# Another stage order on four engines in the attention stage of a ViT block with capped top-1 experts

### Which function is being tuned?

```python
h = patches(x) @ W_tok.T + b_tok                       # (64, 196, 256)
h = h + ssm(layernorm(h))                              # a scan along the 196 patches, two products
n = layernorm(h)
# attention: for each of the 196 patches, over the 64 images; 4 heads of 64
qkv = n @ in_proj_w.T + in_proj_b
attn = softmax(q k^T / 8)
y1 = ln(n + (attn @ v) @ out_proj_w.T + out_proj_b) * g1 + be1
# capped top-1 mixture: 8 experts, capacity S / 8 each
gates = softmax(y1 @ wg); idx = argmax(gates)
loc = rank of the row among the rows of its expert; keep = loc < S // 8
y = (y1_e @ w1_e + b1_e) @ w2_e + b2_e                 # no function between the two products
out = where(keep, gate * y, 0)
return h + ln(y1 + out) * g2 + be2
```

### Which lines change?

The lists of stage functions of stage B are put in another order on ScalarE, GpSimd, VectorE and TensorE. No function changes, nor any tile. Taken around the loop, TensorE's order stays as it was: its list is turned so that a step begins at `turn_e` and ends with `turn_x` and `project`, which moves only where the matmuls of `late_fold`, placed between the last steps, fall.

- VectorE, from `softmax` on: before `softmax, place, o_lo, gates, normalise, logits, shift, top_logit, x_lo, expert, gate_sum, residual, scaled`; after `softmax, place, o_lo, normalise, shift, logits, x_lo, gates, gate_sum, residual, top_logit, scaled, expert`.
- ScalarE, from `exps` on: before `exps, q_out, k_out, x_hi, v_out, z_norm, xg_out, e_log, et_out, squares, o_hi`; after `exps, k_out, q_out, x_hi, z_norm, v_out, xg_out, et_out, squares, e_log, o_hi`.
- GpSimd: before `send, centre, y1, rstd, count`; after `centre, send, rstd, y1, count`.

```diff
@@ -1054,10 +1054,10 @@
                     A(xh[:], b_2, ACT.Copy).then_inc(Q["x2hi"], 1)
 
                 def step(k):
-                    for m, stage in ((k.back(4), squares), (k.back(3), o_hi), (k.back(2), exps),
-                                     (k.back(1), lambda m: qk_out(m, "q_ps", q, 0, "q_out")),
-                                     (k.back(1), lambda m: qk_out(m, "k_ps", kk, FT, "k_out")), (k, x_hi), (k.back(1), v_out),
-                                     (k.back(4), z_norm), (k.back(1), xg_out), (k.back(4), e_log), (k.back(2), et_out)):
+                    for m, stage in ((k.back(2), exps), (k.back(1), lambda m: qk_out(m, "k_ps", kk, FT, "k_out")),
+                                     (k.back(1), lambda m: qk_out(m, "q_ps", q, 0, "q_out")), (k, x_hi),
+                                     (k.back(4), z_norm), (k.back(1), v_out), (k.back(1), xg_out), (k.back(2), et_out),
+                                     (k.back(3), squares), (k.back(4), e_log), (k.back(2), o_hi)):
                         if m.valid(NG):
                             stage(m)
 
@@ -1129,7 +1129,8 @@
                                              rows[:, p, s, :], None).then_inc(scattered[p], 16)
 
                 def step(k):
-                    for m, stage in ((k.back(2), send), (k, centre), (k.back(1), y1), (k, rstd), (k.back(1), count)):
+                    for m, stage in ((k, centre), (k.back(2), send), (k, rstd),
+                                     (k.back(1), y1), (k.back(1), count)):
                         if m.valid(NG):
                             stage(m)
 
@@ -1255,14 +1256,14 @@
 
                 def step(k):
 
-                    for m, stage in ((k.back(2), normalise), (k.back(4), logits), (k.back(4), shift), (k.back(4), top_logit),
-                                     (k, x_lo), (k.back(4), expert), (k.back(3), gate_sum), (k.back(3), residual),
-                                     (k.back(4), scaled), (k.back(1), softmax), (k.back(4), place), (k.back(2), o_lo),
-                                     (k.back(4), gates)):
+                    for m, stage in ((k.back(2), softmax), (k.back(5), place), (k.back(3), o_lo), (k.back(2), normalise),
+                                     (k.back(4), shift), (k.back(4), logits), (k, x_lo), (k.back(5), gates),
+                                     (k.back(3), gate_sum), (k.back(3), residual), (k.back(4), top_logit),
+                                     (k.back(4), scaled), (k.back(4), expert)):
                         if m.valid(NG):
                             stage(m)
 
-                run(dve, step, 0, NG + 4, 6, 48, FOLD)
+                run(dve, step, 0, NG + 5, 6, 48, FOLD)
 
                 dve.wait_ge(cnt_ps, 1)
                 v.tensor_copy(cnt[:], b_1[:, 0:NE]).then_inc(cnt_out, 1)
@@ -1398,8 +1399,9 @@
                     last.then_inc(Q["av_ps"], 1)
 
                 def step(k):
-                    for m, stage in ((k, turn_x), (k.back(3), project), (k.back(2), turn_e), (k, keys), (k.back(1), scores),
-                                     (k.back(2), attend), (k.back(4), rank), (k, queries), (k, values)):
+                    for m, stage in ((k.back(3), turn_e), (k.back(1), keys), (k.back(2), scores), (k.back(3), attend),
+                                     (k.back(5), rank), (k.back(1), queries), (k.back(1), values), (k, turn_x),
+                                     (k.back(3), project)):
                         if m.valid(NG):
                             stage(m)
 
```

### What did one profiled run look like?

One profiled execution on the slowest core, in us unless ns is written; L12 is line 12 of the kernel. 1 busy time (PEld: TensorE's weight loads), 2 busy tenths in 40 slices (PEclk: granted clock), 3 DMA queues, 4 the chain that ended last, 5 costly groups with the idle time before them and its releaser, 6 DMA issues. The chain is left out here.

```text
span 1207.2 us, 35894 instructions
## 1 busy us (share of the span) xinstructions
PE 1078.9 (89%) x11008; PEld 1022.3 (85%) x11009; DVE 1005.5 (83%) x2829; ACT 723.6 (60%) x1616; POOL 767.9 (64%) x1055
## 2 busy tenths in 40 slices
PE   0899999999998999986999999999999977777773
PEld 0799999999998989976999999999999966666662
DVE  5388888888889898982788888888888877999997
ACT  3265656565665657553778787888877833444442
POOL 1366766666676777630466767677676771787777
PEclk9899999999999999998999999999999998999997
DMA  6444545454454556334153343333333347777772
GB/s 204 152 151 132 181 141 177 141 181 143 139 170 129 177 162 182 97 104 142 57 183 124 127 135 121 123 128 125 131 122 122 114 142 210 222 226 223 222 223 72
DMA packets 97646, 182.79 MB, mean 151 GB/s; under 512 B 12351, under 2 KB 62785, under 8 KB 96258
## 3 DMA queue, kind: packets, MB, share of 16 engines
q1 hardware_dynamic: 82820, 141.02, 39.2%
q0 software_dynamic: 13312, 39.75, 8.9%
q10 hardware_dynamic: 1440, 1.07, 0.3%
HBM read 115.04 MB, written 67.80 MB: 151 GB/s over the span
## 5 line engine op out<-in xcount | busy, mean ns | idle before, releaser
L559 POOL TENSOR_TENSOR xl<-xf,xh 128x512 fp32r<-128x512 f32 x141 | 189.3, 1370 | 172.9 <-ACT xh L472 172.9
L318 PE MATMUL ps_h<-wh,xh 128*128 128x256 f32 x588 | 166.7, 283 | 4.9 <-DVE xl L707 4.9
L318 PE MATMUL ps_h<-wh,xl 128*128 128x256 f32 x588 | 166.9, 284 | 0.0
L318 PE MATMUL ps_h<-wl,xh 128*128 128x256 f32 x588 | 166.6, 283 | 0.0
L1536 POOL DMA_INDIRECT out<-res,c_idx x106 | 123.0, 1160 | 52.5 <-issue 37.8
L1670 PE MATMUL c_ps_y<-w,yt 128*128 x424 | 112.4, 393 | 41.7 <-ACT c_py L1500 37.8
L1128 POOL DMA_INDIRECT bins<-rows,slot_i x98 | 109.8, 1120 | 60.0 <-POOL slot_i L1122 40.6
L1670 PEld LDWEIGHTS c_ps_y<-w,yt 128*128 128x128 f32 x424 | 73.2, 192 | 59.6 <-issue 52.3
L318 PE MATMUL b<-x2h,wh 128*128 128x256 f32 x392 | 119.1, 304 | 4.2 <-DVE x2l L1156 3.6
L318 PEld LDWEIGHTS ps_h<-wh,xh 128*128 128x128 f32 x588 | 113.1, 192 | 5.7 <-DVE xl L707 5.6
L318 PEld LDWEIGHTS ps_h<-wl,xh 128*128 128x128 f32 x588 | 112.1, 191 | 0.1
(11 more groups left out here) (286 smaller groups left out, 4012.4 us busy)
## 6 DMA issues: line engine op xcount, KB each, us to landing
xf<-xt SPq DMA_DIRECT2D x49, 768.0 KB, 5.1
row<-bins SPq DMA_DIRECT2D x106, 257.5 KB, 3.2
h_dram<-h1b SPq DMA_DIRECT2D x49, 256.0 KB, 5.3
x_dram<-x2o SPq DMA_DIRECT2D x49, 256.0 KB, 5.4
x<-x_dram SPq DMA_DIRECT2D x98, 128.0 KB, 2.8
rows<-h_dram SPq DMA_DIRECT2D x98, 128.0 KB
w1s<-w1t SPq DMA_DIRECT2D x6, 1024.0 KB, 7.0
w2s<-w SPq DMA_DIRECT2D x8, 516.0 KB, 6.3
```

What stands on the lines that cost most here:

```text
L318: last = nc.tensor.matmul(out_ps, a, b, start=(first and i == 0), stop=(i == len(terms) - 1))
L559: last = nc.gpsimd.tensor_tensor(xl[:, p, part], xf[:, p, part], xh[:, p, part].bitcast(F32), ALU.subtract)
```

### How fast was the old version?

| what | value |
| --- | --- |
| median of 3 runs | 1211.48 us |
| the profiled execution's own time | 1209.03 us |
| its span in the trace | 1207.2 us |
| TensorE (PE) busy | 1078.9 us (89%) |
| VectorE (DVE) busy | 1005.5 us (83%) |
| GpSimd (POOL) busy | 767.9 us (64%) |
| ScalarE (ACT) busy | 723.6 us (60%) |
| granted TensorE clock | 0.982 |

### Did it help?

The kernel now needs 2.6% more time.

The changed kernel takes 1240.26 us (median of 4 runs, 1238.18 to 1242.41) beside 1210.26 us for the kernel before (4 runs): a ratio of 1.0256, 95% interval 1.0234 to 1.0277. It is slower by 30.0 us; 1199 us was forecast.

The account below looks back on a forecast made before the run. The prediction took a loop through VectorE to set stage B's step. Its sum was 1211.5 - 14 (loop gain) + 1 (folds in the drain) = 1198.5 us; it predicted 1199 us, range 1187 to 1213.

Parts of the forecast that it names:

- What sets the step is a loop that runs through VectorE: Stage B: a loop through VectorE, not the full-looking TensorE, sets the step of about 8.2 us; it could lose 0.6 us.
- the forecast gain: Stage B loop: 0.3 us per step over 46 full steps, 14 us in all, limited by VectorE's idle time.
- The 8.2 us that the prediction got by counting stores: Stage B step length, taken as about 320 / 39 us, with two groups' indirect stores marking a step.
- VectorE waits 0.46 us a step for the scores, so it has work to put there: VectorE ahead of the softmax: 17.1 us of waits in 37 steps, to be filled with gate operations, top logit and expert choice.
- The GpSimd order should have slack and add nothing: GpSimd in stage B: putting centre ahead of the stores should have slack and add nothing to the time.
- The moved folds in the drain: TensorE's late folds, moved in the drain: a cost of 1 to 2 us, entered in the sum as 1.
- The strongest way to the other side: Values' copy behind z_norm, or late expert choice, delays softmax: 0.2 us a step, 9 us over 46 steps, 1221 us; slower 0.12.

### Why was the prediction wrong: VectorE was held by GpSimd, and TensorE left nothing to gain?

**The main cause.** The change made the kernel 30.0 us slower (1240.3 instead of 1210.3 us) because GpSimd's `y1` now holds VectorE up. `y1`, an addition of 128x512 that reads SBUF for 1.28 us, was moved to directly behind `rstd`, and VectorE's `shift` to directly behind `normalise`. Both then start at nearly the same moment in five steps of six, and `shift`, a 128x2 product with both inputs in SBUF, takes 1.26 us instead of 0.15, until `y1` has ended. (In the sixth step it is `en`, the product of `normalise` ahead of it, that is held, 1.73 us at most.) `shift` stands ahead of the input's low part, for which the key matmuls wait (in the step read they start 0.13 us after it), so the step grows from 8.36 to 8.89 us: 20.2 us over 38 steps. With `y1` writing a constant and reading nothing, in the otherwise unchanged new order, `shift` took 0.155 us, the step 8.34 us and the kernel 1218.6 us instead of 1240.3. That removes 21.7 of the 30 us; the other 8 us are taken up below. Three more runs show that it is this meeting, not `shift` itself: with GpSimd's old list the hold went to a product in `place` (1.05 us median instead of 0.18; 1234.5 us); with GpSimd's new list alone in the old kernel it went to the logits (1.28 us for a pair that takes 0.36; 1263.1 us); and with `shift` rewritten to have one SBUF tensor input, `y1` ran over it without effect, and in one step of six the hold fell on `en`, the instruction ahead of it (1.63 instead of 0.69 us; 1224.7 us).

The Trainium skill states this rule under "SBUF — State Buffer", section "Who interferes with whom": a VectorE instruction with two SBUF inputs contends with a GpSimd instruction that reads SBUF, and the order of issue decides which of the two blocks. The traces agree: 1.26 us held against 0.15 us free. The section names two exceptions, a GpSimd instruction that only writes SBUF and a VectorE instruction with at most one SBUF input outside the 2-port perf modes. The traces agree there too: nothing was held when `y1` only wrote, and in the kernel before, `y1` ran over the softmax reduction, which reads PSUM, and that took 0.69 us throughout.

**Step by step.**

- *What sets the step is a loop that runs through VectorE.* Wrong; this is the step on which the forecast gain rested. With VectorE waiting for 0.50 us in a step, in the run without `y1`'s reads, the regular step was still 8.33 us, and with two matmuls fewer in the old kernel it fell to 8.11 us. TensorE's own work is the floor. The step read in detail was the one of six that lasts 8.48 us: the loop is unrolled to six steps, and this one stands at its turn. The others last 8.33 us. (The 8.2 us that the prediction got by counting stores is 8.36 us by the starts of the reductions.) In those others the first key matmul starts 0.35 us behind the first transpose of the exponentials, although the low part of the input had been ready for 0.4 to 0.5 us. In the run without `y1`'s reads the distance is the same. What I had read as a stall was 0.13 us, once in six steps. So the forecast gain of 0.3 us a step did not exist: at most 0.02 us a step could be had. Here are a regular step and the turn of the loop in the kernel before, then a step without `y1`'s reads:

```profile
788.96 0.60 PE L1346 MATMUL b<-ident,en 128*128 128x128 f32 x4
789.31 0.36 PE L318 MATMUL b<-x2h,wh 128*128 128x256 f32 x1
...
805.62 0.60 PE L1346 MATMUL b<-ident,en 128*128 128x128 f32 x4
806.11 0.38 PE L318 MATMUL b<-x2h,wh 128*128 128x256 f32 x1
```

```profile
804.67 0.60 PE L1347 MATMUL b<-ident,en 128*128 128x128 f32 x4
805.03 0.36 PE L318 MATMUL b<-x2h,wh 128*128 128x256 f32 x1
```

- *VectorE waits 0.46 us a step for the scores, so it has work to put there.* The wait was real but was slack, the sign that another engine set the pace. The idle time ahead of the softmax went from 17.1 us in 37 steps to 2.2 us in 36, but filling it won nothing: without `y1`'s reads VectorE was idle for as long as before, 0.50 us a step, only in other places. With them the hold, 1.1 us a step on average, used up this slack and lengthened the step by the remaining 0.5 us.
- *The GpSimd order should have slack and add nothing.* Wrong: this term of the sum, put at nothing, is the one that made the kernel slower, by 20.2 us in the loop alone. GpSimd has time to spare, but wherever its `y1` started first, VectorE's instruction with two SBUF inputs beside it was held until `y1` had ended. I asked only whether `y1` would be ready in time, not what it would run beside.
- *The moved folds in the drain (the last steps, in which the pipelines run empty) cost 1 to 2 us.* The way from the softmax reduction 47 to the last expert choice grew by 11.3 us, from 25.8 to 37.0 us; without `y1`'s reads it was 28.5 us. Not all of the 8.5 us between these two is the hold. In the trace of the changed kernel TensorE's granted clock was at its lower level, 1.2 GHz, for 9.6 of the 37.0 us, against 1.0 of the 28.5 us and none of the 25.8 us before. At half the clock that is up to 4.8 us, an estimate. The clock fell at 1000.1 us, as a wait of 2.5 us for the low part of the heads' output ended. The two waits of this kind took 5.5 us (3.0 us without `y1`'s reads, 0.6 us before). Putting TensorE's list back as well, so that the folds stood where they had stood, did not shorten the stretch (29.0 us, 3.8 us of it at the lower level). So the forecast's term for the folds is not shown, and how the 11.3 us divide between hold, clock and the other orders stays open.
- *Not forecast at all: 7.9 us on the way into the loop, reductions 0 to 9.* About half of it is one pause: the step from reduction 5 to 6 took 13.66 instead of 9.54 us. The other half is spread over the steps beside it (the one before took 9.64 instead of 8.33 us). The pause comes from SyncE, whose loads start in the order of the program: the load of rows for the third group waits for the first group's scatter, and behind it stand 2 MB of late expert weights and the next input. On SyncE, in the kernel before and then in the changed one:

```profile
598.89 1.25 SPq L967 DMA_DIRECT2D rows<-h_dram  x2
600.18 1.07 SPq L983 DMA_DIRECT2D w2x<-w  x2
601.35 1.37 SPq L960 DMA_DIRECT2D x<-x_dram  x2
```

```profile
602.98 1.25 SPq L967 DMA_DIRECT2D rows<-h_dram  x2
604.27 1.07 SPq L983 DMA_DIRECT2D w2x<-w  x2
605.44 1.29 SPq L960 DMA_DIRECT2D x<-x_dram  x2
```

The first scatter starts 4.0 us later (597.79 instead of 593.81), as `send` now stands behind `centre`, which waits for the gate sum of a later group. All behind it moves by 4.1 us, and TensorE waits for the input (from 600 to 626 us; us, times, longest):

```profile
PE ps_o L1297 <- DMA x<-x_dram: 4.0, 1, 4.0
```

That wait was 0.2 us before. It was 6.1 us in the run without `y1`'s reads, whose step at this place took 16.70 us, 7.2 us more than before. That is most of the 8.2 us by which this run is still slower than the kernel before. Putting GpSimd's old list back in the changed kernel did not cure it (5.7 us), since there the first scatter, which also waits for `gates`, now late in VectorE's list, started at 597.54. This is read from the traces; no run moved the loads.

The strongest way to the other side that I named gave 1221 us: the values' copy on ScalarE or the late expert choice on VectorE delays the softmax by 0.2 us a step. It is not what happened, since in those same orders, without `y1`'s reads, the step was 8.34 us. It had the direction, but neither the engine, GpSimd, nor the size.

### What carries over to other kernels?

Before an operation is moved on GpSimd or VectorE, list what it will run beside: an addition of 1.3 us on GpSimd that reads SBUF costs nothing beside a reduction from PSUM and 1.1 us beside a two-column product from SBUF. Straight behind the instruction whose semaphore releases VectorE is a risky place for it: here both then started together in five steps of six. And before slack on one engine is counted as gain, find the engine whose instructions stand back to back in a regular step (not the one at the turn of the loop) and take a little work from it: here two matmuls fewer gave 0.22 us a regular step, while idle time on VectorE gave nothing.

### What did the runs show of the hardware?

- A held instruction does not show as waiting. It shows as busy, with a long duration: a 128x2 product in 1.26 us, with no idle time before it. VectorE's busy share went up from 83 to 84% while it did the same work.
- The hold runs both ways. Behind VectorE's `zg` (two SBUF inputs, 0.68 us), GpSimd's copy of two columns, which has one input, took a median of 0.65 us instead of 0.19 in the changed kernel; here is one, with the VectorE instruction it sat behind:

```profile
807.28 0.70 POOL L1117 COPY rows<-s_tab 128x2 f32 x1
```

```profile
807.26 0.68 DVE L1201 TENSOR_TENSOR zg<-zn,rows_c 128x512 f32<-128x512 f32 x1
```

- In the run with `shift` rewritten, its tensor_scalar of 128x1 with one SBUF tensor and a per-partition scalar was never held (198 to 216 ns in 76 instances), although in five steps of six it ran inside `y1`.
- In the drain the granted clock differed between kernels that do the same work there: 9.6 of 37.0 us at the lower level in the changed kernel, 1.0 of 28.5 us without `y1`'s reads and none of 25.8 us before.
